# First chunk normalised by itself, warming transposes, and a first group loaded pair by pair in two queues

## The edit

The x of batch 0 arrives in two transfers, each with its own semaphore. Statistics, root and normalisation are done per chunk in batch 0; the second chunk's statistics stand between normalising the first chunk and copying its turned tokens. TensorE executes 14 transposes of the identity before it waits for the weights. The first group is loaded per pair: SyncE issues the q transfers, ScalarE the k transfers, each pair with a semaphore that the score matmuls of that pair wait for. ScalarE issues them ahead of the root for batches 1 to 3.

```diff
+WARM = 14
+        def load_first(eng, aug, side_parts, pair, side):
+            tok = bass.ds(0, S)
+            for e in range(2):
+                head = 2 * pair + e
+                for at, n in TERM_BLOCKS:
+                    rows = slice(e * HALF + at * DH, e * HALF + (at + n) * DH)
+                    terms = slice(0, n * DH) if side == 0 else slice((3 - n) * DH, 3 * DH)
+                    eng.dma_start(aug[rows, 0, pair, :], side_parts[head, terms, tok]).then_inc(first_loaded[pair], 16)
...
         # SyncE
-            load_x(0)
+            for c in range(C0):
+                load_x_chunk(c)
...
-            for g in range(3):
+            for pair in range(PAIRS):
+                load_first(sp, q_aug, q_parts, pair, 0)
+            for g in range(1, 3):
                 sp.wait_ge(aug_clear, 2 * (g + 1))
                 load_group(sp, 0, g)
...
         # ScalarE
-            root(0, slice(0, TB))
+            for c in range(C0):
+                root(c, slice(c * CT, (c + 1) * CT))
...
-            root(1, slice(TB, T))
+            for i in range(4):
+                act.wait_ge(parts_out[i], 16 * 3 * C0 // 2)
+            act.wait_ge(aug_clear, 2)
+            for pair in range(PAIRS):
+                load_first(act, k_aug, k_parts, pair, 1)
+            root(2, slice(TB, T))
...
         # TensorE
             pe.wait_ge(ident_ready, 1)
+            for _ in range(WARM):
+                pe.transpose(ps[:, 6, 0:P], ident[:], ident[:])
             pe.wait_ge(w_loaded, 64)
...
-                if w % UNITS == 0 and half == 0:
-                    pe.wait_ge(aug_loaded[g % NG], (row + g // NG + 1) * LOADS)
+                if row == 0 and w in (0, UNITS // 2) and half == 0:
+                    pe.wait_ge(first_loaded[2 * w // UNITS], FIRST_LOADS)
+                elif w % UNITS == 0 and half == 0:
+                    pe.wait_ge(aug_loaded[g % NG], (row + g // NG + (1 if g % NG else 0)) * LOADS)
...
         # VectorE
-            layer_norm_stats(0, (0, TB))
+            layer_norm_stats(0, (0, CT))
+            layer_norm_roots(0, (0, CT))
...
             for t in range(CT):
                 normalise(t)
-            keep_xT(0)
+            layer_norm_stats(1, (CT, TB))
+            dve.wait_ge(xT_psum, 1)
+            dve.tensor_copy(xnT[:, 0:CH], ps[:, 0, :]).then_inc(xT_ready, 1)
+            layer_norm_roots(1, (CT, TB))
+            for t in range(CT, TB):
+                normalise(t)
...
-            layer_norm_stats(1, (TB, T))
+            layer_norm_stats(2, (TB, T))
+            layer_norm_roots(2, (TB, T))
```

More of the change, by code:

```diff
@@ L221, in preln_attention_moe_kernel @@
         x_loaded = [sem(f"x_loaded{i}") for i in range(B)]
+        x_first = [sem(f"x_first{i}") for i in range(C0)]
         w_loaded = sem("w_loaded")
@@ L247, in preln_attention_moe_kernel @@
         aug_loaded = [sem(f"aug_loaded{i}") for i in range(NG)]
+        first_loaded = [sem(f"first_loaded{i}") for i in range(PAIRS)]
         mrow_loaded = [sem(f"mrow_loaded{i}") for i in range(NG)]
@@ L313, in preln_attention_moe_kernel @@
         TERM_BLOCKS = ((0, 3), (3, 2), (5, 1))
+        def load_first(eng, aug, side_parts, pair, side):
[6 more added lines that the diff above has]
+                    eng.dma_start(aug[rows, 0, pair, :], side_parts[head, terms, tok]).then_inc(first_loaded[pair], 16)
+        FIRST_LOADS = 2 * 2 * 3 * 16
         def load_group(sp, row, g):
@@ L385, in load_x, with load_x_chunk @@
                              x_tiles[:, b * TB:(b + 1) * TB, :]).then_inc(x_loaded[b], 16)
+            def load_x_chunk(c):
+                sp.dma_start(x_sb[:, c * CT:(c + 1) * CT, :],
+                             x_tiles[:, c * CT:(c + 1) * CT, :]).then_inc(x_first[c], 16)
             def store_chunk(c):
@@ L1154, in layer_norm_stats @@
                 for t in range(*tiles):
-                    if t % TB == 0:
+                    if t < TB and t % CT == 0:
+                        dve.wait_ge(x_first[t // CT], 16)
+                    elif t % TB == 0:
                         dve.wait_ge(x_loaded[t // TB], 16)
@@ L1163, in layer_norm_stats, with layer_norm_roots @@
                 dve.tensor_scalar(var_eps[:, part], mv[:, part, 1], EPS, None, ALU.add).then_inc(var_done, 1)
+            def layer_norm_roots(call, tiles):
+                part = slice(*tiles)
                 dve.wait_ge(std_done, call + 1)
@@ L1190, in keep_xT @@
                 dve.tensor_copy(xnT[:, c * CH:(c + 1) * CH], ps[:, c % 2, :]).then_inc(xT_ready, 1)
-                if c + 1 < C0:
-                    for t in range(CT * (c + 1), CT * (c + 2)):
-                        normalise(t)
             for t in range(CT):
                 normalise(t)
-            keep_xT(0)
+            layer_norm_stats(1, (CT, TB))
[4 more added lines that the diff above has]
+                normalise(t)
             for c in range(C0):
```

## The program it belongs to

```python
x = x + attn(layernorm(x), w_q, w_k, w_v, w_o)   # softmax(q k^T / sqrt(8)) v, then w_o
x = x + ffn(layernorm(x), router, w1, w3, w2, ws1, ws3, ws2)
```

## The kernel as it stood

| what | before |
|---|---|
| median of 3 runs | 899.79 us (898.93 to 901.44) |
| the profiled execution's own time | 897.06 us |
| its span in the profile | 895.2 us |
| TensorE busy | 837.2 us (94%) |
| VectorE busy | 718.9 us (80%) |
| ScalarE busy | 682.5 us (76%) |
| GpSimd busy | 182.3 us (20%) |

### Its profile

The page is one execution under the profiler, slowest core; times in us unless marked ns, Lnnn a source line. Parts: engine busy times, 40 slices in busy tenths (PEclk is TensorE's granted clock), DMA queues, the critical chain, the costliest instruction groups (busy, mean ns, idle before and its releaser), DMA issues.

```text
span 895.2 us, 20080 instructions
## 1 busy us (share of the span) xinstructions
PE 837.2 (94%) x7706; PEld 339.2 (38%) x7706; DVE 718.9 (80%) x929; ACT 682.5 (76%) x1338; POOL 182.3 (20%) x360
## 2 busy tenths in 40 slices
PE   4497999999999999999999999999999979999997
PEld 2132222222223322222232222223222579877787
DVE  5698899999999899999989999998970145544445
ACT  3286799999997899999899999988999613334432
POOL 5065000000014000001400000140036313400174
PEclk9699799999999999999999999999999999999999
DMA  5743921202222020221201011100001110122234
GB/s 155 124 116 91 254 53 25 58 5 59 56 65 58 5 59 21 44 54 58 41 5 41 23 26 43 56 6 4 6 6 52 57 33 2 59 60 57 63 104 139
DMA packets 60237, 50.22 MB, mean 56 GB/s; under 512 B 11792, under 2 KB 49776, under 8 KB 60144
## 3 DMA queue, kind: packets, MB, share of 16 engines
q1 hardware_dynamic: 58096, 44.74, 20.6%
q0 software_dynamic: 2048, 4.20, 1.6%
HBM read 29.38 MB, written 19.14 MB: 54 GB/s over the span
## 4 chain that ended last, share of the span: by engine, by line
PE 52%; DVE 27%; issue 10%; POOL 3%; ACT 3%; DMA 2%; SPq 1%; POOLq 0%; DVEq 0%
DVE neg_max L1221 24%; PE ps L969 15%; PE ps L925 14%; PE ps L1091 6%; PE ps L1114 5%; PE ps L1081 3%; PE ps L911 2%; PE ps L860 2%; PE ps L1101 2%; ACT probs L762 2%; POOL v_aug L565 1%; ACT o_rows L806 1%; PE ps L997 1%; PE ps L865 1%; POOL k_aug L680 1%
## 5 line engine op out<-in xcount | busy, mean ns | idle before, releaser
L1221 DVE TENSOR_REDUCE neg_max<-ps 128x1 f32<-128x1024 f32 x512 | 586.9, 1212 | 24.1 <-PE ps L911 23.3
L762 ACT ACTIVATE probs<-ps 128x512 f32<-128x512 f32 x1024 | 555.8, 596 | 36.3 <-PE ps L925 23.8
L969 PE MATMUL ps<-probs,v_aug 128*32 128x256 f32 x4096 | 328.3, 392 | 10.0 <-ACT o_rows L806 5.4
L911 PE MATMUL ps<-k_aug,q_aug 48*128 48x512 bf16 x1024 | 309.9, 387 | 20.8 <-DMA k_aug<-k_parts 15.0
L925 PE MATMUL ps<-q_aug,k_aug 51*128 51x512 bf16 x1024 | 313.9, 384 | 1.3 <-DVE max_parts L1243 1.0
L969 PEld LDWEIGHTS ps<-probs,v_aug 128*32 128x32 f32 x4096 | 81.2, 108 | 226.7 <-issue 123.6
L925 PEld LDWEIGHTS ps<-q_aug,k_aug 51*128 51x128 bf16 x1024 | 60.2, 94 | 205.9 <-ACT probs L762 181.7
L820 ACT ACTIVATE probs<-ps 128x352 f32<-128x352 f32 (+1 forms) x78 | 37.0, 475 | 55.8 <-PE ps L1081 43.3
L911 PEld LDWEIGHTS ps<-k_aug,q_aug 48*128 48x128 bf16 x1024 | 57.7, 94 | 44.7 <-DVE neg_max L1221 27.7
L1400 DVE TENSOR_TENSOR probs<-probs,ps 128x384 f32<-128x384 f32 x32 | 17.6, 553 | 68.6 <-ACT probs L820 39.2
L1409 DVE TENSOR_TENSOR probs<-probs,ps 128x352 f32<-128x352 f32 x46 | 24.0, 521 | 59.2 <-ACT probs L820 56.0
(11 more groups left out here) (123 smaller groups left out, 470.4 us busy)
## 6 DMA issues: line engine op xcount, KB each, us to landing
q_parts<-probs SPq DMA_DIRECT2D x24, 128.0 KB, 2.3
k_parts<-probs SPq DMA_DIRECT2D x24, 128.0 KB, 2.3
q_aug<-q_parts SPq DMA_DIRECT2D x32, 96.0 KB
k_aug<-k_parts SPq DMA_DIRECT2D x32, 96.0 KB
probs<-x_sorted SPq DMA_DIRECT2D x46, 64.0 KB, 1.9
y_sorted<-probs SPq DMA_DIRECT2D x46, 64.0 KB
w<-L_ffn_w_eDF SPq DMA_DIRECT2D x2, 1408.0 KB, 8.1
x_sorted<-zeros SPq DMA_DIRECT2D x7, 384.0 KB, 2.8
```

What stands on the lines that cost most here:

```text
L762: act.activation(probs[:, n % 2, HEAD_ORDER[p], :], ps[:, ring_bank("scores", n, p), :], ACT.Exp).then_inc(exp_done, 1)
L911: mm = pe.matmul(ps[:, tr_bank(w) + half, :], q_aug[rows, g % NG, pair, t * P:(t + 1) * P], k_aug[rows, g % NG, pair, half * CH:(half + 1) ...
L969: mm = pe.matmul(ps[32 * j:32 * j + 32, ACC, queries], v_aug[:, g % 2, t, j, :], probs[:, n % 2, j, queries], start=(t == 0 and part == 0) ...
L1221: dve.tensor_reduce(neg_max[:, w // UNITS % 2, u:u + 1], ps[:, tr_bank(w):tr_bank(w) + 2, :], mybir.AxisListType.XY, ALU.max, negate=True) ...
```

## Measured

Change in run time: -0.36%.

| what | before | after |
|---|---|---|
| median (22 runs each) | 899.64 us | 896.53 us |
| ratio after to before | 1 | 0.9964 (95% interval 0.9947 to 0.9981) |
| the profiled execution's own time, its span | 897.06, 895.2 us | 894.61, 892.7 us |
| TensorE, VectorE, ScalarE, GpSimd busy | 837.2, 718.9, 682.5, 182.3 us | 840.0, 721.6, 682.5, 181.7 us |

The kernel became faster by about 3.2 us (0.36% of 899.64), between 1.7 and 4.8 us. Executions of one kernel spread widely, and in step with TensorE's mean granted clock: of the changed kernel's 22, those at a mean granted clock of 0.974 or more took 894.38 to 896.9 us, those at 0.971 or less 899.06 to 904.34 us. So times are compared by their intervals, and single profiles only up to the first transposes of batch 1, in the first 40 us.

What follows compares the result with a forecast made beforehand. The stretch before the first score matmul was taken as one chain across the engines: 2 us from the opening and 4 us from the load, cut by ScalarE's issuing to some 4 us, give 895.6 us, range 892.6 to 899.0.

Steps and rivals of the forecast that it cites:

- the opening: Batch 0's load, statistics and normalising by chunk, with the added transposes: parts in DRAM about 2 us sooner.
- the first load: Load of the first group: six transfers per queue and half the bytes, about 4 us less until the first scores.
- ScalarE's issuing: 12 k transfers before the later batches' root, 5 to 6 us: gain at the transposes some 4 us, not 6.
- The warming: First projections on TensorE: 1.5 us come off if the added transposes bring the higher clock forward.
- its way to a slower kernel: ScalarE's k issue: at 1 us per transfer, root, normalising and row maxima move behind it, about 903 us; slower 0.09.
- The total: Whole kernel: 895.6 us, range 892.6 to 899.0; chances 0.68 faster, 0.23 within 0.3%, 0.09 slower.

## Looking back

### Why the prediction was right in its total and wrong in one of its terms

The prediction said 895.6 us, a gain of about 4 us: 2 us from the opening (the first chunk measured and normalised by itself, and the warming transposes) and 4 us from the first load, of which ScalarE's issuing gives 2 us back. The kernel took 896.53 us against 899.64 us, 3.2 us less by the ratio 0.9964 (0.9947 to 0.9981). The main cause of the measured gain is the first group's load, pair by pair in two queues: with that alone the kernel had the same ratio, 0.9964 (0.9943 to 0.9984).

- **The first load: right.** With six transfers per queue and half the bytes to wait for, instead of SyncE's twelve, about 4 us less from the first issue to the first scores was forecast. It fell from 9.6 us (25.77 to 35.40 us) to 5.3 us (26.28 to 31.58 us); the other kernels with this load took 5.4 to 6.5 us from ScalarE's first issue. Before, the last transfer waited for was issued 4.3 us after the first and landed 5.17 us later; with the first pair's k alone on ScalarE it was issued 2.1 us after the first and landed 3.20 us later. How much of this the pairs bring and how much the second queue, no run separates.
- **The opening: wrong.** 2 us sooner was forecast; the second projections came 0.9 us later (17.60 to 18.53 us). The first normalised chunk was turned 1.0 us sooner (10.09 to 9.08 us) where 1.9 us was forecast, and then that was lost. The step that failed took half the statistics as half the time and left GpSimd out. The kernel clears its buffers in this stretch, and some VectorE instructions wait until a running memset ends: the two small additions of epsilon took 0.96 and 1.69 us, and four normalised tiles 1.88 us. With the clearing moved behind the opening they took 0.17, 0.17 and 1.11 us, the second projections came at 15.29 us, and the kernel was at 0.9927 of before. With the same late clearing but the opening of before, the second projections came at 17.32 us and the ratio was 0.9945. So the 2 us of the opening are there in the positions, and the memsets hid them; by time the intervals of these two kernels overlap. The profile before held the hint: its first four normalised tiles took 1.84 us while GpSimd was clearing, the next four, behind the long memsets (the last ended at 11.78 us), 1.11 us:

```profile
8.19 1.84 DVE L1184 TENSOR_SCALAR xn<-x_sb,mv,rstd 128x128 f32<-128x128 f32 x4
...
11.85 1.11 DVE L1184 TENSOR_SCALAR xn<-x_sb,mv,rstd 128x128 f32<-128x128 f32 x4
```

- **The warming: the condition did not hold.** 1.5 us were to come if the added transposes brought the higher clock forward. Without them the kernel was at 0.9963 (0.9942 to 0.9984), and the first projections took 3.78 us with or without. The transposes end some 8 us ahead of the projections; in the one execution in which the clock had risen by the weights' transposes, it was at half again at the projections.
- **ScalarE's issuing: right, its price too high.** Twelve issues ahead of the root of the later batches were to give 2 of 6 us back and put the transposes of batch 1 at 32 to 33 us. They gave 2.0 us back: 3.8 us were won at the first scores, 1.8 us at the transposes. These came at 34.55 us mainly because the opening let the first issue go 2.5 us later than forecast (26.28 instead of 23.8 us). At SyncE's 0.39 us twelve issues make 4.7 us, not the 5 to 6 us of the prediction, and they took 4.66 us; the 1 us each on which its way to a slower kernel rested did not come about. With six of the issues moved to SyncE the transposes came at 33.30 us, but in that profile the row maxima behind them came no earlier.
- **The total: near, and in part by luck.** With the measured terms the prediction's own sum gives 1.8 us: 0.5 us lost in the opening (the first issue at 26.28 instead of 25.77 us), 4.3 us won in the load, 2.0 us given back. That is less than half the forecast. By time it was 3.2 us, with 1.7 us as the lower end of the interval. In the profiled pair another 1.4 us appears behind 84 us, where a half-clock stretch of TensorE ended near 95 us instead of near 100 us, and at the end the spans are 2.5 us apart. Whether such stretches favour the changed kernel on average, or the profile of before was a favourable one (897.06 us, its median 899.64 us), is open. So the total was nearer than its terms.

The opening alone came out at 0.9984 (0.9965 to 1.0003) while its transposes were 1.1 us late: whether it costs or gains a little by itself is not settled.

### What to carry to other kernels

Before forecasting a gain from splitting work on VectorE, lay GpSimd's instructions beside it in the timeline: an instruction of VectorE that is far longer than its size and ends when a memset ends is waiting, and more and smaller instructions give it more chances to. Loading first what is used first, from two queues, shortened the load here, but the transfers stand in the issuing engine's order of work: look at what waits behind them. Warming transposes gained nothing here, 8 us ahead of the work that they were for; look first at what TensorE does in between.

### What the runs showed of the hardware

- **VectorE held by GpSimd's memsets.** An addition on a 128x4 tile took 0.17 us alone and 0.96 or 1.69 us beside a memset, ending within 0.05 us of it. Not every VectorE instruction was held: the first multiplication of the root's refinement, with both inputs in SBUF, took 0.16 us at 6.35 us, in the middle of a memset from 5.90 us on:

```profile
5.90 1.95 POOL L562 MEMSET k_aug<- 32x1024 f32 x2
```

```profile
6.35 0.16 DVE L1210 TENSOR_TENSOR newton<-rstd 128x4 f32<-128x4 f32 x1
```

  The Trainium skill, on the page "SBUF — State Buffer", section "Who interferes with whom", says that VectorE in a two-port mode, which `tensor_scalar` can enter, and GpSimd block each other for a whole instruction, and that a VectorE instruction with two SBUF inputs collides only with a GpSimd instruction that reads SBUF. Both rows agree: the addition is a `tensor_scalar` and waited until the memset ended, and the multiplication did not wait for a memset, which only writes. That the addition ran in a two-port mode is not shown by the trace.
- **Issuing from ScalarE** cost 4.66 us for twelve transfers of the first group, much the same as SyncE's 4.51 us beside it.
- **The granted clock shown for the first microseconds did not fit the matmuls.** In the profile of the whole change the windows give 1.00 (2.4 GHz) from 10 to 15.5 us, while the first projections, which ran in it, took 3.78 us for four instead of 1.96 us later. In the profile with the second pair's k on SyncE the same projections, also 3.78 us, stand in a stretch that is given as 0.50:

```profile
10.00:15.50 5.50, 3.06 (x5) 1.31 (x5) 3.95 (x14) 1.35 (x4) 3.61 (x8) 1.00 0.13 32
```

  The Trainium skill, on the page "TensorE: Matmul & The Clock Gate", section "Seeing it yourself", warns that the clock events of a trace are not always reliable; here the length of equal matmuls decided.
